# One closing phase for each layer's edge lists, and a last stage in batches of four

### What is the reference?

```python
# layer 0: agg[v] = max over the edges of v, of 512 hidden features
neighbors_repr = jax.nn.relu(input_matrix[edge_trg] @ fc_w + fc_b)
agg = jax.ops.segment_max(neighbors_repr, edge_src, num_segments=n_nodes)
...
# layer 1
msg = jax.nn.relu(jnp.concatenate([x[src], edge_attr], axis=-1) @ W_msg + b_msg)
summed = jax.ops.segment_sum(msg, dst, num_segments=n)
mean_msg = summed / jnp.maximum(counts, 1.0)[:, None]
h = jnp.concatenate([x, mean_msg], axis=-1) @ W_upd + b_upd
mu = jnp.mean(h, axis=-1, keepdims=True)
var = jnp.mean(jnp.square(h - mu), axis=-1, keepdims=True)
h = (h - mu) * jax.lax.rsqrt(var + LN_EPS) * gamma + beta
return jax.nn.relu(h + x)
```

### What was edited?

`find_ends` and `join_runs` become one phase, `close_lists`. The ends are computed at the head of VectorE's part, two small matmuls move between the two transposes on TensorE, and the rows (`find_rows`) are worked out after the joined rows have been handed to GpSimd. The last stage is written out in full instead of in a loop: 24 batches of four tiles and one of two, each gather with its indices straight from `mem.last`, a semaphore of its own for each of eight row buffers, transposes as single tiles land, and the product of a batch issued after the second transpose of the next one. Norm statistics, roots and shifts have two buffers each.

```diff
--- before.py
+++ after.py
-def find_ends(nc, s, mem, lists):
...
-def join_runs(nc, s, mem, lists):
+def close_lists(nc, s, mem, lists):
...
-        fetched, turned_runs, cleared, carried, turned_back, joined, put = (
-            sems(x) for x in ("fetched", "turned_runs", "cleared", "carried", "turned_back", "joined", "put"))
-        ends, whole_ends = sb("ends", [P, width]), sb("whole_ends", [P, width])
+        fetched, turned_runs, cleared, carried, turned_back, joined, put, step, ended, begun = (
+            sems(x) for x in ("fetched", "turned_runs", "cleared", "carried", "turned_back", "joined", "put", "step",
+                              "ended", "begun"))
+        ends_rows, whole_ends = sb("ends", [P, width]), sb("whole_ends", [P, width])
         carry = sb("carry", [P, chunks, 1 + P])
-        turned, back = bank("turned"), bank("back")
+        group_start, in_group, count, some, inverse = (
+            sb(x, [P, s.tiles]) for x in ("group_start", "in_group", "count", "some", "inverse"))
+        turned, back, begin_bank = bank("turned"), bank("back"), bank("begin")
...
             for n in numbers:
+                begin = begin_bank[n][:].rearrange("p c d -> p (c d)")[:, 0:s.tiles]
+                pe.wait_ge(ended[n], 1)
+                pe.matmul(begin, mem.ident_wide[:, 0:P], mem.ends[n][:, 1:1 + s.tiles], start=True, stop=False)
+                pe.matmul(begin, mem.ident_wide[:, P:2 * P], mem.ends[n][:, 0:s.tiles], start=False, stop=True
+                          ).then_inc(begun[n], 1)
                 pe.wait_ge(carried[n], chunks)
                 pe.wait_ge(cleared[n], chunks)
...
+            def find_ends(edges):
+                n, span = edges.n, float(edges.span)
+                dve.tensor_scalar(group_start[n][:], mem.span_count[n][:], -1.0, span, ALU.add, ALU.mult
+                                  ).then_inc(step[n], 1)
+                dve.tensor_scalar(in_group[n][:], mem.row_balance[n][:], span, 0.5, ALU.add, ALU.mult
+                                  ).then_inc(step[n], 1)
+                dve.wait_ge(step[n], 2)
+                dve.tensor_tensor(mem.ends[n][:, 1:], group_start[n][:], in_group[n][:], ALU.add
+                                  ).then_inc(ended[n], 1)
+            def find_rows(edges):
+                n, ends = edges.n, mem.ends[edges.n]
+                dve.wait_ge(ended[n], 1)
+                dve.wait_ge(begun[n], 1)
+                begin = begin_bank[n][:].rearrange("p c d -> p (c d)")[:, 0:s.tiles]
+                dve.tensor_tensor(count[n][:], ends[:, 1:], begin, ALU.subtract).then_inc(step[n], 1)
+                dve.wait_ge(step[n], 3)
+                dve.tensor_scalar(some[n][:], count[n][:], 1.0, None, ALU.min).then_inc(step[n], 1)
+                if layer == 0:
+                    dve.tensor_scalar(group_start[n][:], ends[:, 1:], -1.0 - edges.rows, None, ALU.add
+                                      ).then_inc(step[n], 1)
+                    dve.wait_ge(step[n], 5)
+                    dve.tensor_tensor(in_group[n][:], group_start[n][:], some[n][:], ALU.mult).then_inc(step[n], 1)
+                    dve.wait_ge(step[n], 6)
+                    dve.tensor_scalar(mem.last[n][:], in_group[n][:], float(edges.rows), None, ALU.add)
+                else:
+                    dve.tensor_scalar(mem.last[n][:], ends[:, 1:], -1.0, 0.0, ALU.add, ALU.max)
+                    dve.tensor_scalar(count[n][:], count[n][:], 1.0, None, ALU.max).then_inc(step[n], 1)
+                    dve.wait_ge(step[n], 5)
+                    dve.reciprocal(inverse[n][:], count[n][:]).then_inc(step[n], 1)
+                    dve.wait_ge(step[n], 6)
+                    dve.tensor_tensor(mem.scale[:], inverse[n][:], some[n][:], ALU.mult)
+            for edges in lists:
+                find_ends(edges)
             for n in numbers:
                 for c in range(chunks):
                     dve.memset(carry[n][:, c, 0:1], idle).then_inc(cleared[n], 1)
@@ -1273,7 +1255,9 @@
                 dve.wait_ge(turned_back[n], 1)
                 dve.wait_ge(fetched[n], 16)
                 dve.scalar_tensor_tensor(whole_ends[n][:], back[n][:, 0:chunks, :].rearrange("p c d -> p (c d)"),
-                                         mem.run_mask[n][:, 0:1], ends[n][:], op0, op1).then_inc(joined[n], 1)
+                                         mem.run_mask[n][:, 0:1], ends_rows[n][:], op0, op1).then_inc(joined[n], 1)
+            for edges in lists:
+                find_rows(edges)
...
-def over_batches(eng, s, step):
...
-def make_norm(nc, ctx, semaphore, mem, name):
...
-def measure_rows(norm, dve, b, tile):
...
-def take_roots(norm, act, b):
...
-def make_scale_and_shift(norm, dve, b):
...
-def gather_last_rows(pool, s, last, table, staged, rows, copied, begun, landed, used, b, k, u):
-
-    reach(pool, used[k], u)
-    pool.tensor_copy(staged[:, k, :], last[:, bass.ds(b * BATCH, BATCH)]).then_inc(copied, 1)
-    pool.wait_ge(copied, b + 1)
-    pool.sem_inc(begun, 1)
-    for t in range(BATCH):
-        pool.indirect_dma_start(rows[:, k, t, :], None, table,
-                                bass.IndirectOffsetOnAxis(staged[:, k, t:t + 1], 0)).then_inc(landed[k], 16)
...
-    D = s.d
+    D, W = s.d, 4
+    batches = batches_of(s, W, (2,))
     with phase(nc) as (ctx, semaphore):
...
+        landed = [sem(f"landed{t}") for t in range(2 * W)]
+        own_landed, stored = ([sem(f"{x}{k}") for k in range(2)] for x in ("own_landed", "stored"))
+        rows = sb("rows", [P, 2 * W, D])
+        rowsT, own, update, normal, result = (
+            sb(x, [P, 2, W, D]) for x in ("rowsT", "own", "update", "normal", "result"))
+        statistics, moments = sb("statistics", [P, 2, W, 6]), sb("moments", [P, 2, W, 2])
+        root, inverse, shift = (sb(x, [P, 2, W]) for x in ("root", "inverse", "shift"))
+        turned = [ctx.enter_context(nc.psum_tensor(f"after_turned{k}", [P, W, P], F32)) for k in range(2)]
+        product = [ctx.enter_context(nc.psum_tensor(f"after_product{k}", [P, W, D], F32)) for k in range(2)]
...
         @block.gpsimd
         def _(pool):
-            over_batches(pool, s, lambda b, k, u, lagged: gather_last_rows(
-                pool, s, mem.last[BY_DST], mem.result_dram, staged, rows, copied, begun, landed, turned_rows, b, k, u))
+            for tile in range(s.tiles):
+                t = tile % (2 * W)
+                reach(pool, rows_turned, tile - 2 * W + 1)
+                pool.indirect_dma_start(rows[:, t, :], None, mem.result_dram,
+                                        bass.IndirectOffsetOnAxis(mem.last[BY_DST][:, tile:tile + 1], 0)
+                                        ).then_inc(landed[t], 16)
         @block.tensor
         def _(pe):
-            def step(b, k, u, lagged):
-                pe.wait_ge(landed[k], (u + 1) * (16 * BATCH))
-                reach(pe, rowsT_ready, b)
-                for t in range(BATCH):
-                    turn = pe.transpose(turned[:, t, :], rows[:, k, t, :], mem.ident)
-                turn.then_inc(turned_rows[k], 1)
-                if not isinstance(b, int) or b >= 2:
-                    pe.wait_ge(combined, (b - 1) * BATCH)
+            def project(b, size):
+                k = b % 2
                 pe.wait_ge(rowsT_ready, b + 1)
-                for t in range(BATCH):
+                reach(pe, combined, batches[b - 1][0] if b >= 2 else 0)
+                for t in range(size):
                     mm = pe.matmul(product[k][:, t, :], rowsT[:, k, t, :], mem.wu_mean[:], start=True, stop=True)
                 mm.then_inc(product_ready, 1)
-            over_batches(pe, s, step)
+            for b, (first, size) in enumerate(batches):
+                reach(pe, rowsT_ready, b - 1)
+                for tile in range(first, first + size):
+                    pe.wait_ge(landed[tile % (2 * W)], (tile // (2 * W) + 1) * 16)
+                    pe.transpose(turned[b % 2][:, tile - first, :], rows[:, tile % (2 * W), :], mem.ident
+                                 ).then_inc(rows_turned, 1)
+                    if tile == first + 1 and b:
+                        project(b - 1, batches[b - 1][1])
+            project(last, batches[last][1])
         @block.scalar
         def _(act):
...
+            def normalise(b, size):
+                k = b % 2
+                act.wait_ge(moments_made, batches[b][0] + size)
+                act.activation(root[:, k, 0:size], moments[:, k, 0:size, 1], ACT.Sqrt, bias=mem.eps[:, 0:1]
+                               ).then_inc(rooted, 1)
+                act.wait_ge(shifted, b + 1)
+                reach(act, finished, b - 1)
+                for t in range(size):
                     act.activation(normal[:, k, t, :], update[:, k, t, :], ACT.Identity,
...
+                                   bias=shift[:, k, t:t + 1], scale=inverse[:, k, t:t + 1]).then_inc(normalised, 1)
+            for b, (first, size) in enumerate(batches):
```

(132 more changed lines are left out.)

43 lines of the change are left out of this document (removed).

### What does the profiler show before the change?

One profiled execution on the slowest core, in us unless ns is written; L12 is line 12 of the kernel. 1 busy time (PEld: TensorE's weight loads), 2 busy tenths in 40 slices (PEclk: granted clock), 3 DMA queues, 4 the chain that ended last, 5 costly groups with the idle time before them and its releaser, 6 DMA issues. The chain is left out here.

```text
span 4645.8 us, 56069 instructions
## 1 busy us (share of the span) xinstructions
PE 3431.7 (74%) x14280; PEld 2079.8 (45%) x14280; DVE 2570.3 (55%) x5705; ACT 1208.4 (26%) x3291; POOL 3302.2 (71%) x3449
## 2 busy tenths in 40 slices
PE   1288898888989999999677666666666666666654
PEld 0144444444444444444565444444444444444433
DVE  8788788878666666666464333333333333333337
ACT  7211111111222222222364222222222222222223
POOL 0177777777777777777675777777777777777765
PEclk9999999999999999999898888888888888888865
DMA  4177777777777777777685555555555555555534
GB/s 128 55 254 259 259 260 258 266 259 258 261 262 260 266 264 261 261 266 262 198 247 177 166 159 161 159 158 163 160 160 159 160 159 162 159 159 160 162 105 122
DMA packets 375325, 933.04 MB, mean 201 GB/s; under 512 B 86814, under 2 KB 155078, under 8 KB 324968
## 3 DMA queue, kind: packets, MB, share of 16 engines
q1 hardware_dynamic: 197432, 562.76, 33.7%
q0 software_dynamic: 118784, 263.15, 21.2%
q10 hardware_dynamic: 58800, 103.64, 6.1%
HBM read 389.92 MB, written 539.28 MB: 200 GB/s over the span
## 5 line engine op out<-in xcount | busy, mean ns | idle before, releaser
L1050 POOL DMA_INDIRECT e_rows<-h_dram,index x1564 | 1519.5, 972 | 667.0 <-issue 476.1
L1315 POOL DMA_INDIRECT e_rows<-message_dram,index x1548 | 1461.9, 944 | 501.2 <-issue 471.8
L1099 DVE SCALAR_TENSOR_TENSOR e_best<-e_best,mask,e_z 128x512 f32<-128x512 f32 x1564 | 1168.6, 747 | 514.8 <-PE e_z L1135 415.4
L1135 PE MATMUL e_z<-fc_w,e_hT 128*128 128x512 f32 x3128 | 1440.9, 602 | 0.0
L1422 DVE SCALAR_TENSOR_TENSOR e_total<-e_total,mask,e_message 128x128 f32<-128x128 f32 x1564 | 544.2, 348 | 1318.1 <-ACT e_message L1392 1252.6
L1362 PE MATMUL e_z<-e_rows,ident_wide 128*128 128x512 f32 x750 | 519.6, 781 | 603.1 <-DMA e_rows<-message_dram,index 602.6
L1135 PEld LDWEIGHTS e_z<-fc_w,e_hT 128*128 128x128 f32 x3128 | 571.0, 193 | 562.1 <-issue 480.8
L1171 ACT COPY e_hT<-e_turned 128x512 f32<-128x512 f32 x391 | 229.1, 586 | 1666.4 <-PE e_turned L1127 1631.4
L1365 PEld LDWEIGHTS e_z<-wm_attr,e_attrT 128*128 128x128 f32 x3128 | 520.5, 237 | 241.6 <-issue 241.6
L1392 ACT ACTIVATE e_message<-e_z 128x512 f32<-128x512 f32 x391 | 227.6, 582 | 1270.0 <-PE e_z L1365 1258.2
L1365 PE MATMUL e_z<-wm_attr,e_attrT 128*128 128x128 f32 x3128 | 516.4, 320 | 0.0
(11 more groups left out here) (185 smaller groups left out, 2265.2 us busy)
## 6 DMA issues: line engine op xcount, KB each, us to landing
best_dram<-e_best SPq DMA_DIRECT2D x391, 1024.0 KB
result_dram<-e_total ACTq DMA_DIRECT2D x391, 256.0 KB
e_attr<-in_edge_attr_dram SPq DMA_DIRECT2D x391, 224.0 KB
side_sync_rows<-message_dram SPq DMA_DIRECT2D x2048, 0.5 KB
e_rows<-h_dram,index POOLq DMA_INDIRECT x1564
e_rows<-message_dram,index POOLq DMA_INDIRECT x1548
e_attr<-in_edge_attr_dram SPq DMA_DIRECT2D x391, 30.0 KB
h_dram<-h SPq DMA_DIRECT2D x14, 448.0 KB
```

Of the source, the lines that this page charges most:

```text
L1050: pool.indirect_dma_start(rows[:, ch, j, :], None, mem.h_dram, bass.IndirectOffsetOnAxis(mem.index[edges.n][:, c + j:c + j + 1], 0)).then_ ...
L1099: dve.scalar_tensor_tensor(best[:, ch, j, :], state, mem.mask[edges.n][:, c + j:c + j + 1], z[j][:], ALU.add, ALU.max).then_inc(scanned, 1)
L1135: pe.matmul(z[j][:], hT[:, k, j, :], mem.fc_w[:], start=True, stop=True).then_inc(z_ready[j], 1)
L1315: pool.indirect_dma_start(rows[:, ch, j, :], None, mem.message_dram, bass.IndirectOffsetOnAxis(mem.index[BY_DST][:, c:c + 1], 0)).then_inc ...
```

### What were the times without the change?

| What | Value |
|---|---|
| median time of three runs (lowest to highest) | 4647.07 us (4645.34 to 4647.18) |
| the profiled execution: its own time, its span | 4647.55 us, 4645.8 us |
| POOL busy over the span | 3302.2 us (71%) |
| PE busy over the span | 3431.7 us (74%) |
| DVE busy over the span | 2570.3 us (55%) |
| ACT busy over the span | 1208.4 us (26%) |

### What was predicted before the run?

The edge loops, most of the time, stay untouched; savings come at serial hand-overs and in the last stage, where VectorE becomes the limit. Seams 5 + 5, gathers 5, end 10: 25 us less, 4622 us, range 4613 to 4631.

### Did it help?

Change in run time: -0.57%.

The changed kernel takes 4620.38 us (median of four runs, 4619.99 to 4622.61) against 4647.12 us (four runs, 4645.34 to 4650.0): a ratio of 0.9943, with a 95% interval of 0.9926 to 0.996. The profiled executions have spans of 4645.8 and 4618.2 us, 27.6 us apart.

| Stretch | before, us | after, us | difference |
|---|---|---|---|
| start to VectorE's last copy of layer 0's edges (`final`) | 2210.53 | 2212.61 | +2.08 |
| to the next stage's first gather (seam 0) | 21.71 | 16.69 | -5.02 |
| to the last copy of layer 1's edges | 2233.31 | 2231.35 | -1.96 |
| to the last stage's first gather (seam 1) | 16.58 | 11.45 | -5.13 |
| first to last gather of the last stage | 135.08 | 125.78 | -9.30 |

A forecast was written before the change was run, and what follows sets the result against it.

The forecast's parts named there:

- The seams: Hand-overs after layer 0 and layer 1: finding rows hides behind the put of the joined rows, 5 us less each.
- The first gather of the last stage 1 us sooner: Start of the last stage: without the copy of indices the first gather issues 1 us sooner.
- VectorE becomes the limit and gives back half of the gathers' gain: Last stage: VectorE's turn of 5.2 to 5.5 us against 5.0 us of gathers leaves 5 of 10 us.
- The copies of indices are most of what slows the gathers: Last stage: gathers 1.39 us apart against 1.24 us back to back, mostly from index copies; without them 9 us less.
- The end 10 us shorter: Last stage: first batch complete sooner, and two tiles instead of seven end the 28 us tail; together 10 us less.
- The earlier start of the first batch: Last stage: first batch complete after four gathers instead of seven, counted within the 10 us with the shorter tail.
- The strongest rival: Last stage: batches of four run in series, VectorE waiting for ScalarE's roots; 4677 us, chance of slower 0.02.

### Why was the prediction right in its sum and wrong in some of its steps?

The main cause of the 27 us is that time was taken out of a path on which one thing follows another: 10 us by merging one phase away at each of the two seams, 9 us by shorter pauses of GpSimd between the gathers of the last stage, 8 us by shorter turns of VectorE behind the last gather. 4622 us were forecast, 4620.38 us were measured.

**The seams: right.** 5 us each were forecast, because finding the rows would hide behind the put of the joined rows. The trace shows 5.02 and 5.13 us, in the first seam with the rows done at 2226.39 us and the next gather at 2229.30 us, and with only the phases joined the kernel took 4637.78 us, 9.3 us less than before.

**The first gather of the last stage 1 us sooner: wrong, and small.** Without its copy it issues 0.95 us after the stage opens, with it 1.03 us.

**VectorE becomes the limit and gives back half of the gathers' gain: wrong.** This is the step that failed. It forecast 10 us less for the gathers, one of them by an earlier first gather, and 5 us of that lost, because VectorE's turn for four tiles would take 5.2 to 5.5 us against 5.0 us of gathers. The gathers went from 135.08 to 125.78 us, 9.3 us, and nothing was given back. The turn takes 4.62 us when VectorE doesn't wait (4552.61 to 4557.23 us), and four gathers with their pauses 5.19 us (125.78 us over 97 gaps, times four). With two more statistics operations in each of VectorE's turns, which nobody needs, GpSimd's idle time ahead of the gathers stayed at 32.9 us. The estimate was too high because it took the waits inside a turn from the kernel before and held them fixed. That turn of 8.40 us had 7.54 us of operations and 0.86 us between them; the turn of four has 4.73 us of operations, which overlap slightly in the records, and with the old 0.86 us it would have taken 5.6 us. VectorE's timeline before shows two of these waits, first in a turn of the loop and then in the last finishing pass, behind the loop:

```profile
4611.05 1.06 DVE L1788 TENSOR_TENSOR after_normal<-after_normal,gamma 128x896 f32<-128x896 f32 x1
4612.35 1.09 DVE L1793 TENSOR_TENSOR after_normal<-after_normal,h_beta 128x896 f32<-128x896 f32 x1 [0.24 <-DVE after_normal L1788]
4613.76 1.09 DVE L1797 SCALAR_TENSOR_TENSOR after_result<-after_normal,x 128x896 f32<-128x896 f32 x1 [0.32 <-DVE after_normal L1793]
```

```profile
4638.07 1.09 DVE L1788 TENSOR_TENSOR after_normal<-after_normal,gamma 128x896 f32<-128x896 f32 x1 [2.98 <-ACT after_normal L1769]
4639.31 1.09 DVE L1793 TENSOR_TENSOR after_normal<-after_normal,h_beta 128x896 f32<-128x896 f32 x1
4640.57 1.09 DVE L1797 SCALAR_TENSOR_TENSOR after_result<-after_normal,x 128x896 f32<-128x896 f32 x1 [0.18 <-DVE after_normal L1793]
```

0.24 and 0.32 us lie between the three finishing operations in the loop, 0.15 and 0.18 us behind it (0.14 and 0.15 us in the first pass, ahead of the loop, at 4512.01 us), and 0.03 and 0.04 us in the changed kernel. The change dropped both the loop and an increment (`passed`) that stood between each of these waits and its operation. The passes outside the loop have the increments too, so part of these waits came with the loop; that the increment is the rest was not tried on VectorE.

**The copies of indices are most of what slows the gathers: right in place, wrong in mechanism.** The thirteen pauses around the copies account for 8.9 of the 9.3 us (38.60 us of idle time between gathers before, 29.69 us after). But with the copies alone put back most of these pauses were 0.47 to 0.51 us, some 0.17 us longer than where nothing stands between two gathers (0.30 us). With one thing more put back, a semaphore increment between copy and gather for which nobody waits, most were 0.99 us again. So some 0.52 us of each 0.69 us, three quarters, were the increment and not the copy; the change removed it along with the copy. This goes for pauses as the traces show them; the medians of the two runs, 4627.38 and 4629.98 us, lie closer together, and their ranges overlap.

**The end 10 us shorter: right in kind, 8.3 us in size.** With batches of seven, all else as changed, the stretch behind the last gather took 26.53 us instead of 20.32 us; with sevens and, at the end, a batch of five and one of two 23.18 us; the kernel before took 28.59 us. The earlier start of the first batch, which the term also counted, brought nothing that shows: with batches of seven the gathers took 126.08 us, as long as with fours, because GpSimd's gathers set the pace until the last one.

**The strongest rival, that VectorE waits for ScalarE's roots in every batch and the batches run in series: did not come about.** VectorE finishes the batch before while ScalarE takes the roots; in the whole stage it waited once for roots, 0.4 us.

So the sum was close partly by luck, because two errors ran against each other: 4.3 us too little for the gathers, 1.7 us too much for the end, 25 us forecast against 27.6 us in the traces.

### What carries over to other kernels?

Where one engine issues at a fixed pitch, read the gaps between its instructions and what stands in each gap, increments and waits too, before the blame goes to the operation that shows in the row: here a bookkeeping instruction lengthened the pause by three times what the copy next to it did. When a loop is cut into smaller batches, take the waits inside a turn from what the new code will still wait for, not from the old turn. A small last batch shortens what is behind the last transfer: with batches of seven ahead of it by 3.4 us. With batches of four it was not tried apart.

### What did the runs show of the hardware?

A semaphore increment on GpSimd between a wait and an indirect gather lengthened the way from the copy to the gather from 0.27 to 0.78 us, at each of thirteen places.

Gathers issued by GpSimd in the last stage took 0.94 us, or up to 1.41 us in the changed kernel and 1.58 us before, and in every trace those over 1.0 us had company. In the changed kernel 26 of the 52 gathers that overlap one of the three operations with which VectorE finishes a batch (times gamma, plus `h_beta`, plus `x`; two inputs in SBUF, 128 x 512 for most) took over 1.0 us, and none of the 46 others, though some of these run beside VectorE's update or statistics; in the kernel before it was 20 of 42 and none of 56. GpSimd's copies of indices behave alike: in the two runs that put them back into the changed kernel, the nine that ran beside a finishing operation took 0.24 to 0.68 us, the others 0.19 to 0.24 us. The Trainium skill, "SBUF — State Buffer", section "Who interferes with whom", says that a VectorE instruction with two SBUF inputs contends with a GpSimd instruction that reads SBUF. The copies read SBUF and the gathers' indices lie there, and the traces agree; in the changed kernel the 26 longer gathers took 4.8 us more in sum than at 0.94 us each. That the reading of the indices is what meets VectorE was not tried apart. It would account for runs with equal pauses that differ in the gathers' sum: what counts then is how the two engines' phases happen to meet.
